# Expert layers: routing steps on VectorE in pieces of one tile, squares and result copies on ScalarE

## The chip, the core and the metric

The kernel runs on one core of a Trainium2 chip. The core's engines work side by side and wait for each other by semaphores: TensorE (PE, matrix products and transposes), VectorE (DVE), ScalarE (ACT), GpSimd (POOL, here mostly a source of indirect DMAs) and SyncE (SP, here the queue of plain DMAs). The metric is the device time of one execution in microseconds (us); less is better.

## What is computed

An attention block on 2048 tokens of 256 numbers, and then a feed-forward block with routed experts, run twice (`LOOPS` = 2). The change lies in the second:

```python
x = x + _L0_xattn_ref(_layernorm(x, axis=-1), ctx_1024, ...)
x = x + _L0_ffn_ref(_layernorm(x, axis=-1), norm_w, w_macro, w_micro, w1, w2)
...
for _ in range(LOOPS):
    zn = _rmsnorm(z, norm_w)
    x = zn.reshape(T, D)
    combine = _combine_weights(x, w_macro, w_micro)   # softmax, 2 of 4 groups, 1 of 2 experts in each
    h = jax.nn.silu(jnp.einsum('td,efd->tef', x, w1))
    y = jnp.einsum('tef,edf->ted', h, w2)
    mixed = jnp.einsum('ted,te->td', y, combine)
    z = z + mixed.reshape(B, S, D)
```

Each token so goes to two of eight experts (512 hidden units each), and the kernel computes only those two.

## The kernel before

The attention (`block1`, `block2`) is not touched. `block3` holds the feed-forward part. It treats the two halves of the batch (1024 tokens, `HT` = 8 groups of 128) in turn, twice: `PH` = 4 phases. A phase has `NTILE` = 23 tiles; a tile is up to 128 token copies of one expert. `ALL` = 92 tiles run one after the other.

**One tile n.** POOL gathers its token rows from `x_tokens` in DRAM to `xd[n % 4]` (`take_x`). PE turns them (`turn_x`, into `xb`), ACT rounds them (`high_x`, `xThi`), DVE takes the remainder (`low_x`, `xTlo`). PE multiplies with `w1` (`hidden`, 6 matmuls into `hb`), ACT applies Silu (`silu`, into `h`), PE turns that (`turn_h`, into `tb`), ACT and DVE split it (`high_h`, `low_h`), PE multiplies with `w2` (`outward`, 12 matmuls into `yb`), DVE copies `yb` to `yo` (`result`), and POOL scatters it to `y_tokens` in DRAM (`give_y`). There is one `yb` and one `xb`; `outward` n waits for `result` n-1, and `result` n for the scatter n-3.

**The order is written by hand**, for each engine a loop over n. PE in its pass n: `hidden` n, `turn_x` n+1, `turn_h` n-1, side items, `outward` n-2. ACT: `silu` n, functions, `high_x` n+1, `high_h` n-1, side. DVE: `low_x` n+1, `low_h` n-1, `result` n-2, side. POOL in its pass n: `take_x` n, then `give_y` n-`LAG`, which waits until result n-`LAG` is in `yo`; now and then one scaling (`scale_rest`). An engine works strictly in this order, so what waits holds all that stands behind it. `LAG` is 6 and `XB`, the number of `xd` buffers, 4.

**The side work** of phase ph prepares phase ph+1, spread over the tiles i by the constants `LN_AT`, `GATHER_AT`, `RMS_AT`, `X_AT` and `SLOTS_AT`. From i = 4 on DVE adds the expert results of the other half (`add_results`) and squares the sums (`squares`); at i = 7 and 8 stands the root of the mean square, whose Sqrt is on ACT; at 8 the scaling of eight groups (seven on DVE, the last on POOL); at 9 and 10 the transposes of `xn` on PE, at 11 the router's logits; at 12 the Exp; then on DVE `choose_groups` (13), `choose_experts` (14), `count` and `sort` (15, with the one-hot matrices `in_row` and `in_tile`), and at 16 the product of the one-hots on PE ("slots") and `rows_of_slots`, the lists for POOL's gathers and scatters. The first phase's preparation (ph = -1) runs ahead of all tiles; phase 0 prepares the other half with a LayerNorm in addition; phase 3 prepares nothing.

Of the kernel before, what the change touches and what calls it, by code (L numbers as in the profile page):

```python
# [23 lines left out]
ALU = mybir.AluOpType  # L24
ACT = mybir.ActivationFunctionType
# [5 lines left out]
P = 128  # L31
# [25 lines left out]
LN_AT, GATHER_AT, RMS_AT, X_AT = 4, 4, 8, 9  # L57
# [1295 lines left out]
def block3(nc, sem, ident, vkeep, x, ao_d, x1_d, xs_d, ys_d, proj_W, wrT, w1T, w2T, out):  # L1353
# [18 lines left out]
    SLOTS_AT = X_AT + 7  # L1372
    with ExitStack() as ctx:
# [75 lines left out]
        gathered, x1_added = sem("gathered"), sem("x1_added")  # L1449
# [26 lines left out]
        def low_part(eng, i):  # L1476
# [7 lines left out]
        in_tile, in_tile_t, in_tile_q = (onehots[:, NS * P + k * NS * NTILE:NS * P + (k + 1) * NS * NTILE].rearrange(  # L1484
            "p (s i) -> p s i", s=NS) for k in range(3))
# [82 lines left out]
        def _(pool):  # L1568
# [60 lines left out]
            LAG = 6  # L1629
            for n in range(ALL + LAG):  # L1630
                if n < ALL:
                    take_x(n)
                if n >= LAG:
                    give_y(n - LAG)
                ph, i = divmod(n, NTILE)
                if i == RMS_AT + 4 and ph + 1 < PH:
                    scale_rest(ph + 1)

        @block.tensor
        def _(pe):  # L1640
            def take(it):
                i = index[it]
                bank = misc[i % 2]
                if i >= 2:
                    pe.wait_ge(misc_free[i % 2], i // 2)
                kind, n = it[0:2]
                if kind in ("aoT", "x"):
                    _, _, c, q = it
                    if kind == "aoT" and n == 0:
                        pe.wait_ge(first_rows if q == 0 else rows_in, 16)  # L1650
                    elif kind == "aoT":
                        pe.wait_ge(rows_in, 16 * (n + 1))
                    else:
                        pe.wait_ge(xn_ready, HT + DVE_SCALES * n)
                        if n:
                            pe.wait_ge(pool_scaled, (HT - DVE_SCALES) * n)
                    for j in range(4):
                        last = nc.tensor.transpose(bank[:, j * P:(j + 1) * P], xn[:, 4 * q + j, c * P:(c + 1) * P],  # L1658
                                                   ident[:])
                elif kind == "proj":  # L1660
                    if it[2] == 0:
                        pe.wait_ge(small_in, 32)
                        for q in range(2):
                            wait_drained(pe, ("aoT", n, 1, q))
                    for j in range(2):
                        t = 2 * it[2] + j
                        for c in range(DC):
                            last = nc.tensor.matmul(bank[:, j * D:(j + 1) * D], xnT[:, c, t * P:(t + 1) * P],  # L1668
                                                    proj_w[:, c, :], start=(c == 0), stop=(c == DC - 1))
                elif kind == "logits":  # L1670
                    for q in range(2):
                        wait_drained(pe, ("x", n, 1, q))
                    for t in range(HT):
                        for c in range(DC):
                            last = nc.tensor.matmul(bank[:, t * NE12:(t + 1) * NE12], xnT[:, c, t * P:(t + 1) * P],  # L1675
                                                    wr[:, c, :], start=(c == 0), stop=(c == DC - 1))
                elif kind == "slots":
                    pe.wait_ge(flags_ready, n + 1)
                    for cols, flags in ((slice(0, NTILE), in_tile_t), (slice(NTILE, 2 * NTILE), in_tile_q)):
                        for j in range(NS):  # L1680
                            last = nc.tensor.matmul(bank[:, cols], in_row[:, j, :], flags[:, j, :], start=(j == 0),
                                                    stop=(j == NS - 1))
                else:
                    pe.wait_ge(chosen_ready, n + 1)

                    flags = chosen_b[:].rearrange("p t e -> p (t e)")
                    NF = HT * E
                    nc.tensor.matmul(bank[:, 0:NF], tri[:], flags, start=True, stop=False)
# [86 lines left out]
        def _(act):  # L1775
# [6 lines left out]
            def side(ph, i):  # L1782

                n = ph + 1
                for it in items_at(ph, i):
                    if it[0] in ("aoT", "x"):
# [9 lines left out]
                        act.wait_ge(misc_full, k + 1)  # L1796
                        drained(nc.scalar.copy(xnT[:, c, q * 512:(q + 1) * 512], misc[k % 2][:]), it)

            def functions(ph, i):

                n = ph + 1
                if n < B and i == LN_AT + 1:
                    act.wait_ge(ln_var, n + 1)
                    nc.scalar.activation(sd[:, 0, :], sd[:, 0, :], ACT.Sqrt).then_inc(ln_std, 1)
# [31 lines left out]
            for n in range(ALL + 1):  # L1836
# [10 lines left out]
                if n < ALL:  # L1847
                    side(*divmod(n, NTILE))

        @block.vector  # L1850
        def _(dve):
# [79 lines left out]
            def choose_groups(n):  # L1931
# [10 lines left out]

                other = p.unsqueeze(2).to_broadcast([P, HT, G, G])
# [8 lines left out]
            def choose_experts(n):  # L1952
# [7 lines left out]
                eng.tensor_copy(chosen_b[:], chosen[:]).then_inc(chosen_ready, 1)  # L1960
                s.link(eng.tensor_tensor(wg[:], sel[:], lg[:, :, 0:G], ALU.mult))
# [28 lines left out]
            def sort(n):  # L1990
# [39 lines left out]
            def weights_and_table(n):  # L2030
# [5 lines left out]

                s.link(eng.tensor_tensor(tcmp[:], tix[:], ends[0:1, :].unsqueeze(1).to_broadcast([1, NTILE, E]),
# [6 lines left out]
            def side(ph, i):  # L2044
# [6 lines left out]
                if n < B and i == LN_AT:  # L2051
                    dve.wait_ge(x1_ready, n + 1)
                    dve.wait_ge(dve_steps, s.n)
                    for t in range(HT):
                        s.mark(eng.bn_stats(st6[:, t, :], xn[:, t, :]))
                    dve.wait_ge(dve_steps, s.n)
                    for t in range(HT):
                        s.mark(eng.bn_aggr(mv[:, t, :], st6[:, t, :]))
                    dve.wait_ge(dve_steps, s.n)
                    s.mark(eng.tensor_copy(mm[:, :, 1], mv[:, :, 1]))  # L2060
                    root(0, ln_var, (1.0, LN_EPS))
                if n < B and i == LN_AT + 1:
# [4 lines left out]
                    for t in range(HT):  # L2067
# [59 lines left out]
            def result(n):  # L2127
                dve.wait_ge(y_full, n + 1)
                if n >= SL:
                    dve.wait_ge(y_out[n % SL], 16 * (n // SL))  # L2130
                eng.tensor_copy(yo[:, n % SL, :], yb[:]).then_inc(y_ready, 1)  # L2131

# [7 lines left out]
            for n in range(ALL + 2):  # L2140
# [5 lines left out]
                if n >= 2:  # L2146
                    result(n - 2)
# [45 lines left out]
```

## Time and profile before

| what | value |
|---|---|
| time, median of 3 runs (lowest, highest) | 1160.99 us (1160.0, 1193.33) |
| the profiled execution's own time | 1157.82 us |
| its span, first to last instruction | 1156.1 us |
| PE busy | 930.8 us, 81% of the span |
| DVE busy | 675.6 us, 58% |
| ACT busy | 385.6 us, 33% |
| POOL busy | 410.5 us, 36% |
| mean granted clock of PE | 0.852 |

The shares are averages over the whole span; the attention takes the first 620 us or so. The expert tiles run from 704.98 us to 1135 us. In rows of the trace, an arrow and a name in brackets at the end of a row tell how long the engine stood idle ahead of it and what ended that.

### The profile page before, as it was taken

What the parts mean: (1) busy time and instruction counts of PE and PEld (TensorE: products, weight loads), DVE (VectorE), ACT (ScalarE), POOL (GpSimd) and SP (SyncE); (2) the same over time, 40 slices, a digit from 0 to 9 for tenths busy, and PEclk for the clock granted to TensorE, in tenths of its full rate; (3) what the DMA queues carried; (4) which work ended last, traced back from release to release, by engine and by line L of the source; (5) the groups of instructions that cost most, each with busy time, mean ns of one, the idle gap of its engine ahead of it and who ended that gap; (6) DMA issues with size and microseconds to landing.
All of it is one profiled execution on the core that took longest, in us unless ns stands there. A gap on an engine that the chain in (4) does not pass through costs nothing. (4 is left out here: it accounts for less than half of the span.)

```text
span 1156.1 us, 17505 instructions
## 1 busy us (share of the span) xinstructions
PE 930.8 (81%) x5672; PEld 680.1 (59%) x5672; DVE 675.6 (58%) x1506; ACT 385.6 (33%) x623; POOL 410.5 (36%) x421
## 2 busy tenths in 40 slices
PE   4869088989998999899996136887979797979992
PEld 2555065556565655555554135776868686868992
DVE  6751766826595769474600955647483648465644
ACT  0413102423343334343453332442334233423330
POOL 5111633440246034501011703443553354336541
PEclk8768556977898989898987657998998899989996
DMA  7061180371365455625114721221232133213513
GB/s 255 37 146 37 72 213 10 123 190 44 93 179 140 101 128 152 186 52 153 34 34 171 274 78 33 92 79 47 75 127 83 44 108 115 96 47 111 183 69 128
DMA packets 84797, 125.39 MB, mean 108 GB/s; under 512 B 26467, under 2 KB 56934, under 8 KB 84582
## 3 DMA queue, kind: packets, MB, share of 16 engines
q1 hardware_dynamic: 75494, 99.96, 29.3%
q0 software_dynamic: 8832, 24.13, 6.1%
q8 instruction: 55, 0.90, 0.3%
q14 instruction: 32, 0.26, 0.1%
q10 hardware_dynamic: 384, 0.13, 0.0%
HBM read 82.62 MB, written 41.44 MB: 107 GB/s over the span
## 5 line engine op out<-in xcount | busy, mean ns | idle before, releaser
L1096 DVE TENSOR_REDUCE mx<-ring 128x1 f32<-128x512 f32 (+2 forms) x356 | 186.2, 552 | 114.3 <-PE ring L963 82.7
L895 ACT ACTIVATE Pt<-spair 128x1024 f32<-128x1024 f32 (+1 forms) x192 | 155.5, 811 | 257.5 <-PE spair L1002 204.7
L997 PE MATMUL spair<-Q,K 97*128 97x512 f32 (+3 forms) x384 | 169.8, 443 | 15.1 <-issue 12.5
L1609 POOL DMA_INDIRECT y_tokens<-yo,y_row x92 | 98.0, 1065 | 204.3 <-DVE yo L2131 194.8
L959 PE MATMUL ring<-K,Q 96*128 96x512 f32 (+2 forms) x356 | 139.7, 419 | 32.7 <-DMA Q<-q_parts_scratch 31.8
L998 PE MATMUL spair<-Q,K 96*128 96x512 f32 (+3 forms) x384 | 143.4, 373 | 0.0
L1816 ACT ACTIVATE h<-hb 128x512 f32<-128x512 f32 x92 | 55.0, 598 | 256.0 <-PE hb L1718 256.0
L1601 POOL DMA_INDIRECT xd<-x_tokens,x_row x92 | 100.4, 1091 | 55.0 <-issue 26.4
L959 PEld LDWEIGHTS ring<-K,Q 96*128 96x128 f32 x356 | 71.9, 209 | 78.3 <-DVE mx L1096 39.0
L2124 DVE TENSOR_TENSOR xTlo<-xb,xThi 128x256 fp32r<-128x256 f32 x92 | 38.9, 423 | 121.5 <-ACT xThi L1828 120.2
L997 PEld LDWEIGHTS spair<-Q,K 97*128 97x128 f32 x384 | 84.1, 219 | 37.6 <-ACT Pt L895 17.6
L1017 PE MATMUL pv<-Pt,vaug 128*32 128x512 f32 (+3 forms) x768 | 89.1, 542 | 0.0
L861 POOL TENSOR_TENSOR esum<-e 128x32 f32<-128x32 f32 x8 | 2.1, 264 | 232.5 <-ACT e L906 232.3
L1718 PE MATMUL hb<-w1hi,xThi 128*128 x184 | 64.1, 431 | 24.2 <-DVE xTlo L2124 23.2
L998 PEld LDWEIGHTS spair<-Q,K 96*128 96x128 f32 x384 | 81.4, 212 | 3.0
L1740 PE MATMUL yb<-w2hi,hThi 128*128 x368 | 69.9, 314 | 2.4 <-DVE yo L2131 1.0
L2119 DVE TENSOR_TENSOR hTlo<-tb,hThi 128x512 fp32r<-128x512 f32 x92 | 63.4, 689 | 12.9 <-ACT hThi L1822 9.0
L1002 PE MATMUL spair<-mask_k,identb 128*128 128x130 bf16 (+2 forms) x288 | 70.5, 245 | 0.0
L2131 DVE COPY yo<-yb 128x256 f32<-128x256 f32 x92 | 38.8, 422 | 42.3 <-PE yb L1740 41.7
L963 PE MATMUL ring<-mask_q,identb 128*128 128x130 bf16 (+2 forms) x268 | 63.0, 235 | 0.0
L1740 PE MATMUL yb<-w2lo,hThi 128*128 x368 | 61.5, 291 | 0.0
L1740 PE MATMUL yb<-w2hi,hTlo 128*128 x368 | 61.5, 291 | 0.0
(324 smaller groups left out, 1749.9 us busy)
## 6 DMA issues: line engine op xcount, KB each, us to landing
K<-k_parts_scratch SPq DMA_DIRECT2D x64, 192.0 KB, 5.1
Q<-q_parts_scratch SPq DMA_DIRECT2D x64, 192.0 KB, 5.4
Q<-q_parts_scratch SPq DMA_DIRECT2D x128, 96.0 KB, 2.8
yg<-y_tokens SPq DMA_DIRECT2D x32, 256.0 KB, 2.9
q_parts_scratch<-qhi SPq DMA_DIRECT2D x8, 768.0 KB, 3.8
q_parts_scratch<-qlo SPq DMA_DIRECT2D x8, 768.0 KB, 4.0
w1lo<-in_w1T SPq DMA_DIRECT2D x8, 512.0 KB, 9.5
w2lo<-in_w2T SPq DMA_DIRECT2D x8, 512.0 KB, 9.7
```

The lines of the kernel that those rows point to most:

```text
L895: nc.scalar.activation(Pt[:, n % 2, 2 * pair:2 * pair + 2, off:QB], spair[pair][:, :, off:QB], ACT.Exp).then_inc(p_ready, 1)
L959: last = nc.tensor.matmul(bank[:, 0:hi - lo], Q1[0:MROW, slot, qt * P:(qt + 1) * P], K[0:MROW, slot, lo:hi], start=True, stop=not masked)
L997: nc.tensor.matmul(bank[:, o:QB], K[:, slot, keys], Q1[:, slot, q0:q1], start=True, stop=False)
L998: last = nc.tensor.matmul(bank[:, o:QB], K[0:MROW, slot, keys], Q2[:, qb, h, o:QB], start=False, stop=not masked)
L1002: last = nc.tensor.matmul(bank[:, a:b_], identb[:], mask_k[:, ma - kt * P:mb - kt * P], start=False, stop=True)
L1017: last = nc.tensor.matmul(pv[32 * h:32 * h + 32, off:QB], vaug[:, c0:c0 + 32], Pt[:, n % 2, h, off:QB], start=(kt == 0), stop=(kt == (qb + ...
L1096: nc.vector.tensor_reduce(mx[:, h, col:col + 1], bank[:, 0:width], X, ALU.max).then_inc(ring_free, 1)
L1601: pool.indirect_dma_start(xd[:, n % XB, :], None, xs_d[ph % B], at, bounds_check=T - 1).then_inc(xd_in[n % XB], 16)
L1609: pool.indirect_dma_start(ys_d[ph % B], at, yo[:, n % SL, :], None, bounds_check=2 * T + NTILE * P - 1).then_inc(y_out[n % SL], 16)
L1718: last = nc.tensor.matmul(hb[n % 2][:], xT[a][:, n % 2, c * P:(c + 1) * P], w1[b_][:, c, bass.ds(at, F)], start=(m == 0), stop=(m == 3 * D ...
L1740: last = nc.tensor.matmul(yb[:], hT[a][:, n % 2, f * P:(f + 1) * P], w2[b_][:, f, bass.ds(at, D)], start=(m == 0), stop=(m == 3 * FC - 1))
L2119: eng.tensor_tensor(hT[1][:, n % 2, :], tb[n % 2][:], hT[0][:, n % 2, :].bitcast(F32), ALU.subtract).then_inc(hlo_done, 1)
```

## The change

- The side work on DVE is cut into pieces of one tile each, which now reach from tile 4 to tile 22: the logits' part starts one tile later (`X_AT` 10), `rank_groups`, `place_rows`, `place_tiles`, `expert_table`, `combine_weights` and `slot_weights` are parts of former functions, the scaling is done in two tiles, the LayerNorm in halves. The slots come at tile 20 in place of 16, and the combine weights only after them.
- `result` moves from DVE to ACT, behind ACT's side work. Six of eight squares move to ACT (one instruction each, with the sum in it), in tiles 5 to 7; DVE keeps the last two.
- The product of the one-hots is 16 matmuls of 46 columns in place of 32 of 23.
- On POOL `LAG` is 4, and `scale_rest` stands ahead of `give_y`, one tile earlier.

```diff
-LN_AT, GATHER_AT, RMS_AT, X_AT = 4, 4, 8, 9
+LN_AT, GATHER_AT, RMS_AT, X_AT = 4, 4, 8, 10
...
     HI_AT = {1: (0,), 3: (1, 2), 4: (3, 4), 7: (5, 6, 7, 8), 10: (9, 10, 11), 12: (12, 13, 14, 15)}
     DVE_SCALES = 7
     XB, SL = 4, 3
-    SLOTS_AT = X_AT + 7
+    SLOTS_AT = X_AT + 10
...
-            LAG = 6
+            LAG = 4
             for n in range(ALL + LAG):
                 if n < ALL:
                     take_x(n)
+                ph, i = divmod(n, NTILE)
+                if i == RMS_AT + 3 and ph + 1 < PH:
+                    scale_rest(ph + 1)
                 if n >= LAG:
                     give_y(n - LAG)
-                ph, i = divmod(n, NTILE)
-                if i == RMS_AT + 4 and ph + 1 < PH:
-                    scale_rest(ph + 1)
...
                 elif kind == "slots":
                     pe.wait_ge(flags_ready, n + 1)
-                    for cols, flags in ((slice(0, NTILE), in_tile_t), (slice(NTILE, 2 * NTILE), in_tile_q)):
-                        for j in range(NS):
-                            last = nc.tensor.matmul(bank[:, cols], in_row[:, j, :], flags[:, j, :], start=(j == 0),
-                                                    stop=(j == NS - 1))
+                    for j in range(NS):
+                        last = nc.tensor.matmul(bank[:, 0:2 * NTILE], in_row[:, j, :], in_tile_tq[:, j, :],
+                                                start=(j == 0), stop=(j == NS - 1))
...
+            def squares(n, t):
+
+                act.wait_ge(gathered, 2 * (HT * (n - B) + t + 2))
+                act.wait_ge(misc_full, index[("slots", n - 1)] + 1)
+                rows = xnT[:].rearrange("p c q -> p (c q)").rearrange("p (t d) -> p t d", d=D)
+                for j in (t, t + 1):
+                    nc.scalar.activation(rows[:, j, :], z[:, (n % B) * HT + j, :], ACT.Square,
+                                         accum_out=mv[:, j, 1:2]).then_inc(squared, 1)
+
+            def result(n):
+                act.wait_ge(y_full, n + 1)
+                if n >= SL:
+                    act.wait_ge(y_out[n % SL], 16 * (n // SL))
+                nc.scalar.copy(yo[:, n % SL, :], yb[:]).then_inc(y_ready, 1)
...
-                    side(*divmod(n, NTILE))
+                    ph, i = divmod(n, NTILE)
+                    side(ph, i)
+                    if B <= ph + 1 < PH and 0 <= i - GATHER_AT - 1 < 3:
+                        squares(ph + 1, 2 * (i - GATHER_AT - 1))
+                if n >= 2:
+                    result(n - 2)
...
-                if B <= n < PH and 0 <= i - GATHER_AT < 4:
-                    dve.wait_ge(gathered, 2 * HT * (n - B) + 4 * (i - GATHER_AT + 1))
-                    if i == GATHER_AT:
-                        dve.wait_ge(misc_full, index[("slots", n - 1)] + 1)
-                    squares(n, 2 * (i - GATHER_AT))
+                if B <= n < PH and i == GATHER_AT + 3:
+                    dve.wait_ge(gathered, 2 * HT * (n - B + 1))
+                    dve.wait_ge(misc_full, index[("slots", n - 1)] + 1)
+                    squares(n, HT - 2)
                 if n < PH and i == RMS_AT - 1:
                     dve.wait_ge(dve_steps, s.n)
+                    if n >= B:
+                        dve.wait_ge(squared, 3 * HT // 4 * (n - B + 1))
                     root(1, rms_var, (1.0 if n < B else 1.0 / D, RMS_EPS))
...
-                    for t in range(DVE_SCALES if n else HT):
+                if n < PH and 0 <= i - RMS_AT < 2:
+                    for t in (range(0, 3), range(3, DVE_SCALES if n else HT))[i - RMS_AT]:
                         eng.scalar_tensor_tensor(xn[:, t, :], z[:, b * HT + t, :], sd[:, 1, t:t + 1], norm_w, ALU.mult,
                                                  ALU.mult).then_inc(xn_ready, 1)
                 if n < PH and i == X_AT + 2:
                     less_maximum(n)
+                if n < PH and i == X_AT + 3:
+                    choose_groups(n)
                 if n < PH and i == X_AT + 4:
-                    choose_groups(n)
+                    rank_groups()
                 if n < PH and i == X_AT + 5:
                     choose_experts(n)
                 if n < PH and i == X_AT + 6:
                     count(n)
-                if n < PH and i == X_AT + 6:
+                if n < PH and i == X_AT + 7:
                     sort(n)
+                if n < PH and i == X_AT + 8:
+                    place_rows()
+                if n < PH and i == X_AT + 9:
+                    place_tiles()
                 if n < PH and i == SLOTS_AT:
-                    weights_and_table(n)
+                    expert_table(n)
                     rows_of_slots(n)
+                if n < PH and i == SLOTS_AT + 1:
+                    combine_weights()
+                if n < PH and i == SLOTS_AT + 2:
+                    slot_weights(n)
...
-                if n >= 2:
-                    result(n - 2)
```

The first place is POOL at the start of the tile loop (`xd` is the gather, `y_tokens` the scatter). Before:

```order
181 L1601 DMA xd<-x_tokens,x_row 128x256 [waits xs_out0,rows_ready]
182 L1601 DMA xd<-x_tokens,x_row 128x256 x3
183 L1601 DMA xd<-x_tokens,x_row 128x256 [waits x_turned] x3
184 L1609 DMA y_tokens<-yo,y_row 4992x256 [waits y_ready]
185 L1601 DMA xd<-x_tokens,x_row 128x256 [waits x_turned]
186 L1609 DMA y_tokens<-yo,y_row 4992x256 [waits y_ready]
```

And now, at the same place of POOL's queue:

```order
181 L1601 DMA xd<-x_tokens,x_row 128x256 [waits xs_out0,rows_ready]
182 L1601 DMA xd<-x_tokens,x_row 128x256 x3
183 L1601 DMA xd<-x_tokens,x_row 128x256 [waits x_turned]
184 L1609 DMA y_tokens<-yo,y_row 4992x256 [waits y_ready]
185 L1601 DMA xd<-x_tokens,x_row 128x256 [waits x_turned]
186 L1609 DMA y_tokens<-yo,y_row 4992x256 [waits y_ready]
```

Seven gathers stood ahead of the first scatter, now five; from there on both alternate. The second place is DVE in phase 1, tiles 5 and 6, and the third DVE from the counts on. Before, tiles 5 and 6:

```order
732 L2124 TENSOR_TENSOR xTlo<-xb,xThi 128x256
733 L2119 TENSOR_TENSOR hTlo<-tb,hThi 128x512
734 L2131 COPY yo<-yb 128x256
735 L1906 SCALAR_TENSOR_TENSOR z<-yg,wt,z 128x256 x4
736 L1913 TENSOR_TENSOR xnT<-z 128x512
737 L1914 TENSOR_REDUCE mv<-xnT 128x2
```

And now on DVE, the same tiles:

```order
711 L2178 TENSOR_TENSOR xTlo<-xb,xThi 128x256
712 L2173 TENSOR_TENSOR hTlo<-tb,hThi 128x512
713 L1927 SCALAR_TENSOR_TENSOR z<-yg,wt,z 128x256 x4
714 L2178 TENSOR_TENSOR xTlo<-xb,xThi 128x256
715 L2173 TENSOR_TENSOR hTlo<-tb,hThi 128x512
```

The copy, the square and the sum have left DVE; they stand on ACT between `hThi` and the next Silu. From the end of `sort` on, DVE before:

```order
678 L2006 TENSOR_SCALAR tile_of<-idx 128x16
679 L2007 TENSOR_TENSOR xnT<-rows_iota,row_in 128x2048
680 L2009 TENSOR_TENSOR xnT<-tiles_iota,tile_of 128x368
681 L2011 TENSOR_SCALAR xnT<-xnT,token_in 128x368
682 L2012 TENSOR_TENSOR xnT<-xnT,token_tile 128x368
683 L2124 TENSOR_TENSOR xTlo<-xb,xThi 128x256
```

And now on DVE, from the same step:

```order
786 L2034 TENSOR_SCALAR tile_of<-idx 128x16
787 L2178 TENSOR_TENSOR xTlo<-xb,xThi 128x256
788 L2173 TENSOR_TENSOR hTlo<-tb,hThi 128x512
789 L2038 TENSOR_TENSOR xnT<-rows_iota,row_in 128x2048
790 L2178 TENSOR_TENSOR xTlo<-xb,xThi 128x256
791 L2173 TENSOR_TENSOR hTlo<-tb,hThi 128x512
792 L2043 TENSOR_TENSOR xnT<-tiles_iota,tile_of 128x368
```

Each piece is now followed by a tile's `xTlo` and `hTlo`, which stood behind all of them.

## Rows read from the trace of the kernel before

**Rows 1.** Busy time by phase: stretch, length, busy us by engine (instructions), clock, DMA share, GB/s.

```profile
704.98:824.62 119.64, 101.65 (x668) 89.95 (x669) 66.12 (x190) 43.38 (x85) 47.85 (x47) 0.93 0.20 67
824.62:937.01 112.39, 94.60 (x648) 84.52 (x649) 67.36 (x175) 39.06 (x79) 50.85 (x49) 0.92 0.25 83
937.01:1049.56 112.55, 94.73 (x648) 84.66 (x649) 67.45 (x175) 38.85 (x79) 50.69 (x49) 0.92 0.28 92
1049.56:1126.82 77.26, 77.19 (x529) 69.87 (x529) 42.15 (x82) 29.75 (x66) 43.59 (x41) 1.00 0.38 126
```

**Rows 2.** The same (PE, PEld, DVE, ACT, POOL), tiles 18, 6, 9, 16, 22.

```profile
918.23:921.72 3.49, 3.49 (x26) 3.16 (x25) 1.55 (x4) 1.35 (x3) 1.75 (x2) 1.00 0.22 75
846.66:851.20 4.54, 3.73 (x24) 3.23 (x25) 4.40 (x10) 1.36 (x3) 2.36 (x2) 1.00 0.52 168
...
861.32:870.80 9.48, 6.04 (x32) 5.42 (x33) 6.42 (x16) 3.60 (x6) 3.94 (x4) 0.84 0.34 114
...
900.99:914.09 13.10, 6.04 (x56) 5.43 (x57) 9.19 (x30) 1.35 (x3) 2.07 (x2) 0.67 0.07 24
932.18:937.01 4.83, 3.63 (x26) 3.07 (x25) 2.15 (x5) 1.45 (x3) 2.55 (x4) 1.00 0.23 70
```

**Rows 3.** Timeline of DVE, phase 1: start us, busy us, instruction.

```profile
842.73 1.91 DVE L1906 SCALAR_TENSOR_TENSOR z<-yg,wt,z 128x256 f32<-128x256 f32 x4
...
846.00 0.42 DVE L2124 TENSOR_TENSOR xTlo<-xb,xThi 128x256 fp32r<-128x256 f32 x1
...
863.21 3.77 DVE L2098 SCALAR_TENSOR_TENSOR xn<-z,sd,vkeep 128x256 f32<-128x256 f32 x7
```

**Rows 4.** Timeline of DVE, counts, sort and one-hots of phase 1.

```profile
901.58 0.21 DVE L1982 TENSOR_TENSOR fits<-misc,thr 128x64 f32<-128x64 f32 x1
...
904.08 0.22 DVE L1995 TENSOR_TENSOR place<-base,misc 128x64 f32<-128x64 f32 x1
...
906.38 2.29 DVE L2007 TENSOR_TENSOR xnT<-rows_iota,row_in 128x2048 bf16<-128x2048 int32 x1
...
910.06 0.42 DVE L2124 TENSOR_TENSOR xTlo<-xb,xThi 128x256 fp32r<-128x256 f32 x1
```

**Rows 5.** Timeline of all engines, undisturbed tiles of phase 1.

```profile
919.63 0.38 PE L1704 MATMUL xb<-ident,xd 128*128 128x128 f32 x2
...
919.83 0.60 ACT L1816 ACTIVATE h<-hb 128x512 f32<-128x512 f32 x1 [2.12 <-PE hb L1718]
...
921.92 0.42 DVE L2131 COPY yo<-yb 128x256 f32<-128x256 f32 x1
...
923.16 1.03 POOL L1609 DMA_INDIRECT y_tokens<-yo,y_row  x1 [1.12 <-DVE yo L2131]
...
924.49 1.04 POOL L1601 DMA_INDIRECT xd<-x_tokens,x_row  x1 [0.30 <-issue]
```

**Rows 6.** The chain that ended last: start us, us, what.

```profile
877.53 3.48 PE misc L1675 x32
...
910.12 1.01 PE misc L1681 x32
```

**Rows 7.** Timeline of all engines, the root and scaling of phase 1.

```profile
858.09 1.28 ACT L1807 ACT_TABLE_LOAD   x1
...
864.04 1.06 POOL L1622 TENSOR_SCALAR xn<-z,sd 128x256 f32<-128x256 f32 x1
```

**Rows 8.** Timeline of all engines, the first phase's preparation and first gather.

```profile
671.68 2.94 ACT L1780 CAST w2hi<-w2lo 128x1024 fp32r<-128x1024 f32 x3
...
698.50 1.36 POOL L1601 DMA_INDIRECT xd<-x_tokens,x_row  x1 [23.35 <-DVE x_row L2028]
...
701.63 0.69 PE L1704 MATMUL xb<-ident,xd 128*128 128x128 f32 x2 [5.63 <-DMA xd<-x_tokens,x_row]
```

**Rows 9.** DMA issues, us to landing: from 915 to 935, and from 1050 to 1110.

```profile
y_tokens<-yo,y_row POOLq DMA_INDIRECT x6, 2.4
...
y_tokens<-yo,y_row POOLq DMA_INDIRECT x17, 3.4
```

More of the change, by code:

```diff
@@ L1448, in block3 @@
         xs_out = [sem(f"xs_out{b}") for b in range(B)]
-        gathered, x1_added = sem("gathered"), sem("x1_added")
+        gathered, x1_added, squared = sem("gathered"), sem("x1_added"), sem("squared")
         xd_in = [sem(f"xd_in{i}") for i in range(XB)]
@@ L1483, in block3 @@
         in_row = onehots[:, 0:NS * P].rearrange("p (s r) -> p s r", s=NS)
-        in_tile, in_tile_t, in_tile_q = (onehots[:, NS * P + k * NS * NTILE:NS * P + (k + 1) * NS * NTILE].rearrange(
-            "p (s i) -> p s i", s=NS) for k in range(3))
+        in_tile = onehots[:, NS * P:NS * (P + NTILE)].rearrange("p (s i) -> p s i", s=NS)
+        in_tile_tq = onehots[:, NS * (P + NTILE):NS * (P + 3 * NTILE)].rearrange("p (s i) -> p s i", s=NS)
         norm_w = vkeep[:, VEC["norm_w"][0]:VEC["norm_w"][1]]
@@ L1796, in side @@
                         act.wait_ge(misc_full, k + 1)
+                        if first_use and n >= B:
+                            act.wait_ge(squared, 3 * HT // 4 * (n - B + 1))
                         drained(nc.scalar.copy(xnT[:, c, q * 512:(q + 1) * 512], misc[k % 2][:]), it)
+            def squares(n, t):
[10 more added lines that the diff above has]
+                nc.scalar.copy(yo[:, n % SL, :], yb[:]).then_inc(y_ready, 1)
             def functions(ph, i):
                 n = ph + 1
-                if n < B and i == LN_AT + 1:
+                if n < B and i == LN_AT + 2:
                     act.wait_ge(ln_var, n + 1)
@@ L1835, in _ @@
             high_x(0)
-            for n in range(ALL + 1):
+            for n in range(ALL + 2):
                 if n < ALL:
@@ L1941, in choose_groups, with rank_groups @@
                                          ALU.mult))
+            def rank_groups():
+                p = lg[:, :, 0:G]
                 other = p.unsqueeze(2).to_broadcast([P, HT, G, G])
@@ L1960, in choose_experts, with combine_weights @@
                 eng.tensor_copy(chosen_b[:], chosen[:]).then_inc(chosen_ready, 1)
+            def combine_weights():
+                pairs = lg[:, :, G:NE12].rearrange("p t (g m) -> p t g m", m=2)
                 s.link(eng.tensor_tensor(wg[:], sel[:], lg[:, :, 0:G], ALU.mult))
@@ L2004, in sort, with place_rows, place_tiles @@
                 flat = idx[:].rearrange("p w t -> p (w t)")
-                s.mark(eng.tensor_scalar(row_in[:], flat, P - 1, None, ALU.bitwise_and))
+                s.link(eng.tensor_scalar(row_in[:], flat, P - 1, None, ALU.bitwise_and))
                 s.link(eng.tensor_scalar(tile_of[:], flat, 7, None, ALU.logical_shift_right))
+            def place_rows():
                 s.mark(eng.tensor_tensor(in_row, rows_iota[:].unsqueeze(1).to_broadcast([P, NS, P]),
                                          row_in[:].unsqueeze(2).to_broadcast([P, NS, P]), ALU.is_equal))
+            def place_tiles():
                 s.link(eng.tensor_tensor(in_tile, tiles_iota[:].unsqueeze(1).to_broadcast([P, NS, NTILE]),
                                          tile_of[:].unsqueeze(2).to_broadcast([P, NS, NTILE]), ALU.is_equal))
-                s.mark(eng.tensor_scalar(in_tile_q, in_tile, token_in[:, 0:1], None, ALU.mult))
-                s.link(eng.tensor_tensor(in_tile_t, in_tile, token_tile[:].unsqueeze(2).to_broadcast([P, NS, NTILE]),
+                s.mark(eng.tensor_scalar(in_tile_tq[:, :, NTILE:2 * NTILE], in_tile, token_in[:, 0:1], None, ALU.mult))
+                s.link(eng.tensor_tensor(in_tile_tq[:, :, 0:NTILE], in_tile, token_tile[:].unsqueeze(2).to_broadcast([P, NS, NTILE]),
                                          ALU.mult))
@@ L2028, in rows_of_slots, with slot_weights @@
                 eng.tensor_scalar(x_row[:, b], y_row[:, b], T - 1, None, ALU.bitwise_and).then_inc(rows_ready, 1)
-            def weights_and_table(n):
+            def slot_weights(n):
                 b = n % B
@@ L2035, in weights_and_table, with expert_table @@
                     s.link(eng.tensor_reduce(wt[:, b, w, :].unsqueeze(2), scratch[:], X, ALU.add))
+            def expert_table(n):
+                b = n % B
                 s.link(eng.tensor_tensor(tcmp[:], tix[:], ends[0:1, :].unsqueeze(1).to_broadcast([1, NTILE, E]),
@@ L2053, in side @@
                     dve.wait_ge(dve_steps, s.n)
-                    for t in range(HT):
+                if n < B and 0 <= i - LN_AT < 2:
+                    first = HT // 2 * (i - LN_AT)
+                    for t in range(first, first + HT // 2):
                         s.mark(eng.bn_stats(st6[:, t, :], xn[:, t, :]))
                     dve.wait_ge(dve_steps, s.n)
-                    for t in range(HT):
+                    for t in range(first, first + HT // 2):
                         s.mark(eng.bn_aggr(mv[:, t, :], st6[:, t, :]))
+                if n < B and i == LN_AT + 1:
                     dve.wait_ge(dve_steps, s.n)
@@ L2061, in side @@
                     root(0, ln_var, (1.0, LN_EPS))
-                if n < B and i == LN_AT + 1:
+                if n < B and i == LN_AT + 2:
                     root_end(0, ln_std, n + 1)
@@ L2066, in side @@
                     s.mark(eng.tensor_tensor(mv[:, :, 1], mv[:, :, 1], sd[:, 0, :], ALU.mult))
-                    for t in range(HT):
+                if n < B and 0 <= i - LN_AT - 2 < 2:
+                    first = HT // 2 * (i - LN_AT - 2)
+                    for t in range(first, first + HT // 2):
                         zt = z[:, b * HT + t, :]
@@ L2125, in low_x @@
                                   ALU.subtract).then_inc(xlo_done, 1)
[L2127 to L2131, printed above, removed]
             dve.wait_ge(consts, 1)
@@ L2139, in _ @@
             low_x(0)
-            for n in range(ALL + 2):
+            for n in range(ALL + 1):
                 first_next = (n + 1) % NTILE == 0
```

## The prediction

> **What bounds the kernel now.** I looked at the shares of the engines first: TensorE (PE) is the busiest, but that is an average over parts with different limits. The change touches only the last part, so I cut it into its four expert phases of 23 tiles, each from its first `hidden` to the next one's [rows 1]: phase 0 takes 119.64 us, phases 1 and 2 take 112.39 and 112.55, phase 3, of which the row holds 22 tiles, 77.26. Phase 3 carries no routing: 77.26 / 22 = 3.51 us a tile, PE busy in 77.19 of it. A tile without side work lasts 3.49 [rows 2]. At that pace 23 tiles are 80.3 us, so routing costs 39 us in phase 0 and 32 in each of phases 1 and 2: some 104 us, less what PE itself must do, could be won.
>
> The same view by single tiles of phase 1 [rows 2] tells what holds PE. Tile 6 lasts 4.54 with VectorE (DVE) busy in 4.40: DVE is the bound. The side work runs from 842.73, where `add` (1.91) starts, through a square and a sum to 846.00, where the next `xTlo` starts [rows 3]: 3.27 us. Tile 9 lasts 9.48, PE busy in 6.04, since its transposes wait for seven scalings of 3.77 in one go [rows 3]. Tile 16 lasts 13.10, PE again busy in 6.04 and at 0.67 of full clock: in it DVE runs `count`, `sort` and the one-hots from 901.58 to 910.06 [rows 4] while PE waits for the flags.
>
> In a bare tile DVE is busy 1.55 of 3.49 and ScalarE (ACT) 1.35 [rows 2]; GpSimd (POOL) scatters one result and gathers one tile of tokens, 1.03 and 1.04 with 0.30 between [rows 5].
>
> **What the pieces save.** Beside side work of 3.27 DVE needs 4.54 - 3.27 = 1.27 a tile; without `yo`, 0.42 long [rows 5] of which some 0.08 overlaps, 0.93. So side work up to 3.49 - 0.93 = 2.56 costs PE nothing. The pieces by [rows 4]: `count` 2.5, `sort` 2.3, `place_rows` 2.29, `place_tiles` 1.4; `add` 1.91 and the scalings, 3/7 and 4/7 of 3.77 [rows 3], fit too. Only tile 7 (add, square, sum, root: 3.27 and about 0.5) doesn't, nor do the tiles with a square root.
>
> What stays, over a bare tile, in phase 1: the transposes of `xn` in tiles 10 and 11, 1.05 each (eight; four times the `xb` pair's 0.38 [rows 5] is 1.5 and counts the overlap twice), and 0.7 more in tile 10, as the second scaling ends late; logits 3.48 in tile 12 [rows 6] and 0.8 for a low-clock stretch behind them (tile 9 shows 0.84 and tile 16 0.67 [rows 2]; 0 to 1.6); counts 0.65; the slots, 32 matmuls in 1.01 [rows 6], now 16 wider ones: 0.5 (0 to 1.01); the turn of the phase, 4.83 for tile 22 [rows 2]. The Sqrt of tile 8 needs a table load of 1.28 [rows 7], behind which `xThi` queues, and its root now comes late: tile 8 about 4.95, tile 9 about 4.05; the Exp tile 4.76.
>
> Six squares go to ACT, in pairs ahead of `result`. No row has this form: between 0.42 (`yo`, as wide) and 0.60 (Silu, twice as wide) each [rows 5]; I take 0.5. A pair then ends 0.5 us after `yb` is full and delays the result, and what is queued behind it, by about 0.3. The compiled order has 23 table loads in both kernels, so Square adds none. Behind `result` on ACT stands the next Silu, whose input is 1.6 us away: hidden. The root's new wait on DVE, for the last pair, is over when DVE's own square is.
>
> **What it costs: the gather.** `LAG` 6 becomes 4, so POOL issues the gather of tile n+1 behind the scatter of result n-4, no longer of n-6. I follow it through [rows 5]. Let hidden n-1 start at 921.72, where outward n-4 has ended. The scatter is issued at 923.16 (+1.44), the gather at 924.49 (+2.77). Before, this gather was for transposes at 3 x 3.49 + 1.40 = +11.87. Now they are those of `turn_x` n+1, which PE reaches at 3.49 + 1.40 = +4.89. The gather takes L from issue to landing. The kernel's first: issued 698.50, PE released at 701.63, 3.13 with an issue of 1.36 [rows 8]; with the usual 1.04 [rows 5] that is L = 2.81. It lands at +5.58, 0.7 late. From `turn_x` to the next hidden are 2.09 (919.63 to 921.72), so two tiles take at least 2.77 + 2.81 + 2.09 = 7.67, and 7.75 with a part of PE's weight load, which no longer runs ahead: **3.87 a tile in place of 3.49**. Side work on PE covers it (the tile behind a long one is 3.49), but two in a row never take less than 7.75. Bounds: with L = 2.4, as the scatters land in a quiet stretch [rows 9], 3.63; with L = 3.13 and 0.24 of weight load 4.12. I take 2.81, the same instruction.
>
> The Trainium skill (DMA: Bandwidth & Descriptors, the fit for software-descriptor DMAs in the section on the two cost components) gives 2.0 us plus bytes / 436e3, for 128 KB an estimate of 2.3 us, and by it a tile would take 3.6. The first gather's row says 3.13 here, and the row decides.
>
> Traffic lengthens L. In the first 60 us of phase 3 (`residual_scratch` read back, `yg` read, output written) scatters land after 3.4 in place of 2.4 [rows 9]; so far a gather had two tiles more and nobody waited. I add 5 us in phase 3, where half of each 1.0 counts in some ten tiles, 3 in phases 1 and 2 each and 1 in phase 0 (0 to twice that).
>
> POOL's scaling (1.06 [rows 7] and a product) now stands ahead of a scatter, which it makes some 0.5 late; the transposes of tiles 10 and 11 hide that, and without them it would be 0.5 a phase.
>
> **The start.** Ahead of the first tile ACT now has `w2hi` x3, 2.94 us [rows 8], between the two pairs of `xnT` copies. The logits begin 2.2 later, and DVE waits for counts and slots where it used to compute weights, 0.9: hidden 0 starts 3 us later.
>
> **Sum.** Phase 1: tiles 0 to 4 19.1 (five of 3.87, the first shorter); 5 to 7 12.15 (4.05 with the squares); 8 4.95; 9 4.05; 10 5.2; 11 4.55; 12 6.97; 13 4.76; 14 to 19 23.25 (three pairs of 7.75, which cover the counts); 20 4.65; 21 and 22 8.3; together 97.9. With traffic 3 and clock 0.8: 101.7, 10.7 below 112.39; both phases -21.5. Phase 0: tiles 0 to 3 four bare ones, two `proj` items of 3.48 (as many columns as the transposes and logits) and one pair of transposes, 22.1; 4 to 9, with LayerNorm in halves and two roots, 25.4; 10 to 22 as in phase 1 57.7; traffic 1: 106.2, so -13.4. Phase 3: 11 pairs of 7.75 and 5: 90.2, so +12.9. Start +3. The tail stays, as results go out as they come. Sum -19. The profiled execution took 1157.8 (a span of 1156.1 and 1.7 around it), so 1139; the median of the runs shown, 1161, lies 3 above it: **1142 us**.
>
> **Rivals.**
> - *The gather stays hidden* (L near 2.1). Then 3.87 is 3.49 in some 70 tiles, 27 us, and 9 of the 12 of traffic go: 1106. For it: the pieces then bring all they promise. Against it: both rows of indirect DMAs, 2.4 and 3.13. Chance 0.2.
> - *Slower than before.* Place: `turn_x`, late in every phase. It decides from 19 / 70 = 0.27 a tile more, an average L of 2.81 + 0.54 = 3.35, where the scatters of phase 3 are already. With L = 3.6 in 70 tiles: 1142 + 28 = 1170; for over 2% slower (1184) it takes L = 4.0. Against it: phases 1 and 2 have less traffic. Chance 0.15.
> - *The stalls stay*: `xTlo` stays late, since hand-overs between engines fill the 2.56. Half of the some 50 us that the pieces bring in phases 0 to 2 would be lost, about 1165. Against it: DVE's side work starts ahead of `yb`'s end now. Chance 0.1.
> - My forecast 0.55, its own range 1125 to 1160 (70 tiles at 3.63 or at 4.12).
>
> Two per cent, 23 us, is about what a measurement of this kernel tells from no change; faster is below 1138. Of the forecast's 0.55 some 0.24 lie below that, with the first rival 0.44; above 1184 lie 0.06; 0.5 remain. The range goes from the first rival to just short of the slower one: 1106 to 1166.
>
> **What would show it.** Right: in nearly every tile of phase 3 PE's `xb` waits for DMA `xd`, pitch near 3.87, the phase near 90 us; phases 1 and 2 near 102; the long waits for flags and scalings gone. Wrong: phase 3 still at 77 (gather hidden); `xTlo` waits in tiles 5 to 7 (pieces too long); `yb` waiting for ACT's `yo` (squares dearer than 0.6).

## The result, and the profile after

The changed kernel takes 1171.76 us (median of 9, 1166.25 to 1194.09) beside 1160.99 for the kernel before: a ratio of 1.0109, 95% interval 1.0068 to 1.015. In a second series (e1) it was 1166.19 beside 1164.56, ratio 1.0028, 0.9987 to 1.0069. So the change brings nothing, or costs about 1%; the forecast was 1142 and a range that ended at 1166. Of each kernel's executions some are disturbed, longer and at a lower clock: medians here are of all of them, ratios and intervals of the undisturbed ones alone, and the profiles of the first series, e5, e9 and e10 are of disturbed ones.

In the first profile of the changed kernel the attention part alone was 22 us longer than in the kernel before; the rows here are therefore of e1, the same kernel again. The expert part begins with the load of `xn`; this is its row in the chain of work that ended last (start us, us, what), and the span from the page:

```profile
span 1161.9 us, 17412 instructions
...
PE 947.3 (82%) x5608; PEld 676.3 (58%) x5608; DVE 630.8 (54%) x1402; ACT 428.8 (37%) x739; POOL 408.1 (35%) x421
```

```profile
624.47 4.85 DMA xn<-attn_scratch
```

I call span less this start the expert part: 1161.9 - 624.5 = 537.4 us here, 544.0 in the first profile, 534.9 before (1156.1 - 621.2). It is what all kernels below are compared by, since the attention ahead of it, which nobody edits, took between 618 and 647 us in the profiled executions. It comes from one execution of each kernel, and the same kernel gave 537.4 and 544.0, so a difference of less than some 7 us says little by itself. Busy time by phase of the changed kernel, which answers to [rows 1]:

```profile
708.22:817.70 109.48, 100.56 (x652) 86.56 (x653) 57.74 (x167) 51.56 (x106) 43.70 (x42) 0.98 0.20 68
817.70:923.85 106.15, 96.77 (x632) 81.78 (x633) 54.20 (x147) 50.77 (x114) 49.91 (x48) 0.98 0.27 88
923.85:1035.72 111.87, 100.20 (x633) 84.52 (x633) 54.15 (x147) 51.15 (x114) 50.65 (x48) 0.95 0.28 92
1035.72:1133.81 98.09, 88.06 (x528) 71.93 (x529) 34.37 (x64) 39.63 (x88) 45.53 (x43) 0.98 0.31 102
```

Phase 0 is 10.2 us shorter, phase 1 6.2 and phase 2 0.7, and phase 3, which had hardly a stall (PE busy 77.19 of 77.26 us), is 20.8 longer. The granted clock went up in phases 0 to 2, from 0.92 or 0.93 to 0.95 to 0.98, and down in phase 3, from 1.00 to 0.98. Who PE waits for over these four phases (us in total, times, longest), before and then now:

```profile
PE hb L1718 <- DVE xTlo L2124: 23.2, 25, 2.7
PE misc L1681 <- DVEq L2014: 20.4, 3, 6.8
PE misc L1658 <- DVE xn L2098: 10.4, 3, 3.5
```

```profile
PE xb L1703 <- DMA xd<-x_tokens,x_row: 19.3, 24, 3.1
PE hb L1717 <- DVE xTlo L2178: 17.4, 12, 6.4
PE hb L1717 <- issue: 3.0, 8, 0.7
PE yb L1739 <- issue: 2.1, 10, 0.3
```

The waits for flags and scalings are gone, as the pieces promise. In their place PE waits 24 times for a gather. Its timeline in phase 3, a stretch with little other DMA traffic (answers to [rows 5]; `hb` is the start of a hidden):

```profile
1083.08 0.73 PE L1717 MATMUL hb<-w1hi,xThi 128*128 x2
1083.08 0.37 ACT L1813 COPY yo<-yb 128x256 f32<-128x256 f32 x1 [1.24 <-PE yb L1739]
...
1084.27 1.03 POOL L1609 DMA_INDIRECT y_tokens<-yo,y_row  x1 [2.06 <-ACT yo L1813]
...
1085.60 1.05 POOL L1601 DMA_INDIRECT xd<-x_tokens,x_row  x1 [0.30 <-issue]
...
1086.83 0.72 PE L1717 MATMUL hb<-w1hi,xThi 128*128 x2
...
1088.98 0.44 PE L1703 MATMUL xb<-ident,xd 128*128 128x128 f32 x2 [0.49 <-DMA xd<-x_tokens,x_row]
...
1090.06 0.76 PE L1739 MATMUL yb<-w2hi,hThi 128*128 x4 [0.20 <-issue]
...
1091.79 0.72 PE L1717 MATMUL hb<-w1hi,xThi 128*128 x2
```

Two tiles take 8.71 us, 1083.08 to 1091.79: the gather is issued at +2.52, PE is released 3.38 later, and from there it is 2.81 to the next hidden. Earlier in the phase, under the traffic of the residual and the output, the same pair of rows stands further apart, 7.01 (the DMA engines are busy 0.87 of this time, and 0.24 of the 3.38 above):

```profile
1063.78 1.05 POOL L1601 DMA_INDIRECT xd<-x_tokens,x_row  x1 [0.31 <-issue]
...
1070.79 0.44 PE L1703 MATMUL xb<-ident,xd 128*128 128x128 f32 x2 [3.15 <-DMA xd<-x_tokens,x_row]
```

### The profile page after: what moved, and what is told of

It reads as the page before. It is cut to its first block and busy times, and to the rows that moved or that the text cites. A ratio compares the mean times of both kernels' runs of the same rounds, so it can differ in the third digit from the quotient of the medians.

```text
span 1187.6 us, 17412 instructions
## 1 busy us (share of the span) xinstructions
PE 964.7 (81%) x5608; PEld 688.7 (58%) x5608; DVE 635.2 (53%) x1402; ACT 427.7 (36%) x739; POOL 408.3 (34%) x421
## 5 line engine op out<-in xcount | busy, mean ns | idle before, releaser
L997 PE MATMUL spair<-Q,K 97*128 97x512 f32 (+3 forms) x384 | 173.3, 452 | 14.8 <-issue 12.1
L959 PE MATMUL ring<-K,Q 96*128 96x512 f32 (+2 forms) x356 | 146.2, 437 | 37.4 <-DMA Q<-q_parts_scratch 36.5
L998 PE MATMUL spair<-Q,K 96*128 96x512 f32 (+3 forms) x384 | 146.3, 381 | 0.0
L959 PEld LDWEIGHTS ring<-K,Q 96*128 96x128 f32 x356 | 76.0, 221 | 85.6 <-DVE mx L1096 40.3
L1717 PE MATMUL hb<-w1hi,xThi 128*128 x184 | 67.0, 446 | 22.0 <-DVE xTlo L2178 16.9
L1813 ACT COPY yo<-yb 128x256 f32<-128x256 f32 x92 | 34.4, 374 | 99.4 <-PE yb L1739 99.2
L1739 PEld LDWEIGHTS yb<-w2hi,hThi 128*128 128x128 f32 x368 | 52.2, 190 | 14.3 <-issue 13.3
```

The lines of the kernel that those rows point to most:

```text
L959: last = nc.tensor.matmul(bank[:, 0:hi - lo], Q1[0:MROW, slot, qt * P:(qt + 1) * P], K[0:MROW, slot, lo:hi], start=True, stop=not masked)
L997: nc.tensor.matmul(bank[:, o:QB], K[:, slot, keys], Q1[:, slot, q0:q1], start=True, stop=False)
L998: last = nc.tensor.matmul(bank[:, o:QB], K[0:MROW, slot, keys], Q2[:, qb, h, o:QB], start=False, stop=not masked)
L1717: last = nc.tensor.matmul(hb[n % 2][:], xT[a][:, n % 2, c * P:(c + 1) * P], w1[b_][:, c, bass.ds(at, F)], start=(m == 0), stop=(m == 3 * D ...
L1739: last = nc.tensor.matmul(yb[:], hT[a][:, n % 2, f * P:(f + 1) * P], w2[b_][:, f, bass.ds(at, D)], start=(m == 0), stop=(m == 3 * FC - 1))
```

## The experiments

Theory A: the gather, issued two tiles later by `LAG` 4, eats what the pieces save. Theory B: the pieces and the moves to ACT save little themselves. Each ratio is to the kernel before in the same series.

**e1, the changed kernel again.** No edit.

> The changed kernel once more, for rows of an undisturbed execution and as a neighbour of the next three on the same chip. Both theories expect 1166 to 1172 us. From its trace: phases 0 to 2 near 110 us each, phase 3 (22 tiles) near 97 instead of 77.

1166.19 us, ratio 1.0028 (0.9987 to 1.0069); phase 3 98.09.

**e2, POOL's loop as before.**

```diff
-            LAG = 4
+            LAG = 6
...
-                ph, i = divmod(n, NTILE)
-                if i == RMS_AT + 3 and ph + 1 < PH:
-                    scale_rest(ph + 1)
                 if n >= LAG:
                     give_y(n - LAG)
+                ph, i = divmod(n, NTILE)
+                if i == RMS_AT + 4 and ph + 1 < PH:
+                    scale_rest(ph + 1)
```

> The changed kernel with POOL's loop as before: LAG 6, and the scaling behind the scatter, one tile later. Theory A, the late gather eats what the pieces save: phase 3 is back at 77 us for 22 tiles, PE waits for no gather, phases 1 and 2 fall by some 12 us each to 96 to 98, and the time to 1110 to 1125 us. Theory B, the pieces themselves save little since hand-overs to ScalarE (squares, result) hold PE: phase 3 falls, but phases 1 and 2 stay above 105, and the time is 1145 us or more.

1105.15 us, ratio 0.9515 (0.9454 to 0.9577): 61 us less than e1 in the same series, and 52 less in the expert part (485.4 against 537.4). Busy time by phase:

```profile
710.92:814.25 103.33, 97.67 (x653) 86.64 (x653) 57.59 (x167) 50.63 (x106) 44.34 (x43) 0.97 0.21 72
814.25:909.54 95.29, 90.52 (x632) 81.06 (x633) 53.98 (x147) 49.24 (x114) 50.53 (x49) 0.98 0.29 98
909.54:1004.86 95.32, 90.20 (x633) 80.92 (x633) 54.12 (x147) 49.23 (x114) 50.39 (x49) 0.98 0.33 109
1004.86:1082.31 77.45, 77.37 (x529) 69.83 (x529) 34.05 (x63) 37.57 (x87) 46.31 (x43) 1.00 0.38 130
```

Phase 3 is back at 77.45, phases 1 and 2 are at 95.3, 17 us under the kernel before. For PE no wait for a gather is left over all four phases:

```profile
PE hb L1717 <- DVE xTlo L2178: 18.6, 12, 6.3
PE hb L1717 <- issue: 2.0, 3, 0.7
PE yb L1739 <- issue: 0.4, 2, 0.3
```

Theory B falls. The gather waits listed for e1 are only 19.3 us of the 52 that `LAG` 4 costs; the rest must lie in what follows them, or in waits too short to be listed.

**e3, one tile of lead.** `LAG = 5` in place of 4 in the changed kernel.

> The changed kernel with LAG 5 alone: the gather is issued one tile, about 3.5 us, earlier. Theory A: it was late by 0.7 to 2.5 us in quiet stretches, so one tile of lead hides it except under traffic: phase 3 at 77 to 80 us and the time within 5 us of the kernel with LAG 6. If gathers of 6 us and more decide, it stands halfway between LAG 4 and LAG 6. Theory B: as for LAG 6.

1109.99 us, ratio 0.957 (0.949 to 0.965), expert part 492.4 against 485.4 with 6. One tile of lead is enough save under traffic: phase 3 takes 81.29, with one tile of 7.43.

**e4, the late gather alone.** The kernel before, with

```diff
-            LAG = 6
+            LAG = 4
...
+                ph, i = divmod(n, NTILE)
+                if i == RMS_AT + 2 and ph + 1 < PH:
+                    scale_rest(ph + 1)
                 if n >= LAG:
                     give_y(n - LAG)
-                ph, i = divmod(n, NTILE)
-                if i == RMS_AT + 4 and ph + 1 < PH:
-                    scale_rest(ph + 1)
```

> The kernel before with LAG 4 alone (the scaling on POOL moved ahead of the scatter and two tiles earlier, without which it would not run). Theory A: phase 3 goes from 77 to about 97 us, each quiet tile of phases 0 to 2 (some ten a phase) from 3.49 to 4.2, in all 35 to 45 us more: 1195 to 1205 us. Theory B: the lead of the gather is of little weight, under 10 us more: 1165 to 1170 us.

1214.26 us, ratio 1.0377 (1.0296 to 1.0458); the expert part grows from 534.9 to 587.6, by 53 us, more than the 35 to 45 expected. The cost of `LAG` 4 is seen from both sides: 53 us on the kernel before, 52 (485.4 to 537.4) on the changed one.

**e5, one read of the expert's number a tile**, at `LAG` 4. I asked why it is 2.81 us from the waited gather to the next hidden, when in [rows 5] it is 2.09. PE reads the expert's number from a table twice a tile, ahead of `hidden` and ahead of `outward`, and in its queue the second read stood behind the wait.

```diff
-            def outward(n, e):
+            def outward(n, at):
...
-                at = pe.snap(e * D)
...
+            outs = {}
...
-                    hidden(n, expert_of(n))
+                    e = expert_of(n)
+                    outs[n] = pe.snap(e * D)
+                    hidden(n, e)
...
-                    outward(n - 2, expert_of(n - 2))
+                    outward(n - 2, outs.pop(n - 2))
```

> The changed kernel (LAG 4) with one edit on PE: the expert's number is read from the table once a tile, ahead of hidden, and kept for outward two passes later; before, outward reads it again, and that read stands in PE's queue behind the wait for the gather. Theory R, restart: where PE has waited for the gather, turn_x to the next hidden takes 2.8 us instead of 2.09, since the read and the instructions behind it are taken up only after the wait; without the read it falls to about 2.3, some 45 late tiles give 20 us, phase 3 goes from 98 to about 92 and the time from 1166 to 1145 us. Rival: the 0.7 us lie in the matmuls or in hTlo, and the time stays at 1160 to 1168.

1153.49 us, ratio 0.9856 (0.9799 to 0.9912), expert part 523.2, 14 less than e1. The timeline of PE in phase 3:

```profile
1107.85 0.44 PE L1703 MATMUL xb<-ident,xd 128*128 128x128 f32 x2 [0.41 <-DMA xd<-x_tokens,x_row]
1108.12 0.60 PE L1728 MATMUL tb<-ident,h 128*128 128x128 f32 x4
1108.48 0.73 PE L1738 MATMUL yb<-w2hi,hThi 128*128 x4
...
1109.99 0.65 PE L1717 MATMUL hb<-w1hi,xThi 128*128 x2
```

From the released transposes to the next hidden are now 2.14 us. That holds for nearly all waits in tiles without side work on PE: 2.13 to 2.23 us in 21 of 22 of them, where e1 has 2.70 to 2.96 in 15 of 17. The waits of PE in phase 3 name no "issue" ahead of `yb` any more, where e1 has five; for the gather itself PE waits longer, as it comes earlier (e5, then e1):

```profile
PE xb L1703 <- DMA xd<-x_tokens,x_row: 11.3, 10, 2.2
PE hb L1717 <- DVE xTlo L2180: 1.2, 1, 1.2
PE hb L1717 <- issue: 0.2, 1, 0.2
```

```profile
PE xb L1703 <- DMA xd<-x_tokens,x_row: 7.3, 8, 3.1
PE hb L1717 <- DVE xTlo L2178: 1.1, 1, 1.1
PE yb L1739 <- issue: 1.1, 5, 0.3
PE hb L1717 <- issue: 0.2, 1, 0.2
```

Phase 3 takes 91.97, where I had expected 92. The whole gained 13 us by the medians, and 1.7%, the expected 20, by the ratios (1.0028 and 0.9856).

**e6, result back on DVE**, at `LAG` 6: taken out of ACT's loop and put behind `low_h` in DVE's.

```diff
-                if n >= 2:
-                    result(n - 2)
...
                     low_h(n - 1)
+                if n >= 2:
+                    result(n - 2)
```

> The changed kernel with POOL's loop as before (LAG 6) and result back on DVE behind hTlo. Theory A: a tile's side work on DVE may then be 2.22 instead of 2.56 us, so count, sort, place_rows, combine_weights and the scalings, 2.3 to 2.6 us each, come to the bound: 1 to 2 us a phase, 1108 to 1112 us against 1105. Rival: result on DVE is as good, since all pieces have slack: 1103 to 1107.

1128.54 us, ratio 0.9736 (0.9668 to 0.9803), expert part 499.1: the move of `result` is worth 14 us there (23 by the medians, of two series). That is more than the 3 to 7 expected. Tiles with a scaling or a piece above 2.2 us gain 0.2 to 0.5 each; phase 0 alone, 110.1 against 103.3, holds half of it, 3.1 of that in its tiles 12 and 13, where the clock fell to 0.80. So part of the 14 is the clock's.

**e7 and e12, squares back on DVE**, at `LAG` 6, the same kernel twice: `squares(n, 2 * (i - GATHER_AT))` in DVE's tiles 4 to 7 and no squares on ACT.

> The changed kernel with POOL's loop as before (LAG 6) and all squares back on DVE, in tiles 4 to 7. Theory A: side work 3.27 us plus 0.93 makes 4.2 us in tiles 5 to 7 of phases 1 and 2 instead of 3.49: 2 to 3 us a phase, 1109 to 1112 us. Rival: no difference, 1103 to 1107.

> The kernel of e7 once more. Its expert part was 486 us, as with the squares on ScalarE, but its time 20 us longer, all of it ahead of the expert part, in code that no edit touches, at a lower clock. If that is a matter of the execution, the time now is near 1107; if it belongs to this program, near 1125 again.

1125.49 and 1121.27 us, ratios 0.9678 (0.9607 to 0.975) and 0.9686 (0.9593 to 0.9779). The expert part is 486.2 and 486.8, only 1 us above e2: tiles 5 to 7 are at 4.05 to 4.37 us instead of 3.49, but tiles 12 and 13, at full clock in these two profiles, take some 1.5 less. The rest of the 16 to 20 us lies ahead of the expert part, in the attention. It came again, so it seems to belong to the program; yet between 200 and 500 us its granted clock was 0.78 to 0.88 in e7 and 0.90 to 0.91 in e12. What causes it stays open.

**e8, the casts of the start**, at `LAG` 6: in `HI_AT` key 11 in place of 10.

> The changed kernel with POOL's loop as before (LAG 6), and in the first preparation the three w2hi casts on ScalarE stand behind the second pair of xnT copies (key 11 in place of 10). Theory: the logits ahead of the first tile start 2.2 us earlier, as in the kernel before, and so does hidden 0: 1103 us against 1105. Rival: the casts are needed by the low parts and nothing is won.

1107.12 us, ratio 0.9545 (0.9485 to 0.9604). From the load of `xn` to hidden 0 it takes 85.8 us, in e2 86.1: nothing won.

**e9, the three edits of e2, e5 and e8 together.**

> The changed kernel with three edits: POOL's loop as before (LAG 6), the w2hi casts behind the second pair of xnT copies, and one read of the expert's number a tile. With theory R (a wait ahead of the read costs 0.64 us more) the stalls that are left, tiles 8, 10 and 13 of three phases, each lose half a microsecond: 4 to 6 us under the kernel with the first two edits, about 1101 us. Rival: these stalls come ahead of hidden, where the read is still made, and nothing is won: 1105 to 1107.

1104.27 us, ratio 0.9525 (0.9462 to 0.9588), expert part 478.2, the lowest, 5 under e8, which alone would say little; but the tiles show where it comes from. Tile 10 of phase 1 takes 4.68 in place of 5.50, the counts' and slots' tiles 3.98 and 3.96 in place of 4.48 and 4.49 (e8). In the time of the whole kernel e2, e8 and e9 cannot be told apart.

**e10, the pieces alone**, at `LAG` 6: result and squares both back on DVE, the edits of e6 and e7.

> The changed kernel with POOL's loop as before (LAG 6), and both result and the squares back on DVE: the pieces alone. From the first load of the expert part to the end, which is 535 us in the kernel before and 485 with LAG 6: theory A, the two moves add up (14 us for result, 1 for the squares alone), and with both on DVE tiles 5 to 7 are at 4.5 us again: 504 us, some 30 of the 50 us being the pieces'. Rival: without the moves the pieces do not fit, and less than 15 us are left: 520 or more.

1133.11 us, ratio 0.9714 (0.9617 to 0.9811), expert part 508.1.

**e11, the moves alone**: the kernel before with result and six squares on ACT, as in the diff of the change, nothing split.

> The kernel before (LAG 6, side work unsplit) with result and six squares on ScalarE: the moves alone. Theory A: tiles 5 to 7 fall from 4.5 to 3.5 us in phases 1 and 2, tile 16 stays at 13 us and tile 9 at 9: 7 to 12 us less, an expert part of about 525 us. Rival: tile 16 shortens as well, as result no longer waits behind DVE's one-hots and PE runs on: 515 us or less.

1145.63 us, ratio 0.9845 (0.9793 to 0.9897), expert part 523.6. By the expert parts, of the 49.5 us of e2 the pieces alone bring 26.8 and the moves alone 11.3, and the other 11 come only together. By the ratios of the whole it is 4.9% against 2.9% and 1.6%, which leaves 5 us. So that pieces and moves are each worth something is shown, and how much comes only together is not.

## Why the prediction was wrong

**The step that failed is one term of the gather's sum**: "From `turn_x` to the next hidden are 2.09 (919.63 to 921.72), so two tiles take at least 2.77 + 2.81 + 2.09 = 7.67, and 7.75 with a part of PE's weight load". The 2.09 is from a tile in which PE never waited. After a wait it is 2.81. e5 took the second read of the expert's number away and measured 2.14, and with it the last pairs of phase 3 are 7.75 and 7.70, the forecast's figure. That the read begins only when the wait ends is the reading that fits; no row shows the inside of PE's queue. The other two terms partly offset each other: the gather is issued at +2.52 and not +2.77 (ACT copies `yb` at once), and PE is released 2.77, 2.94, 2.95, 3.38 and 3.89 us after it in the five quiet pairs, 3.2 in the mean and not 2.81. Together 2.52 + 3.2 + 2.81 is 8.5 for two tiles; the pairs of e1 from 1083.08 on last 8.0 to 9.2 us.

The phases show how far this goes (us; 22 tiles in phase 3):

| phase | forecast | e1, two reads | e5, one read |
|---|---|---|---|
| 0 | 106.2 | 109.5 | 107.4 |
| 1 | 101.7 | 106.2 | 101.7 |
| 2 | 101.7 | 111.9 | 110.1 |
| 3 | 90.2 | 98.1 | 92.0 |

With one read phases 0, 1 and 3 come out within 2 us of the forecast, as sums. Each had some traffic in it, 12 us in all. Traffic did delay gathers: five releases in e1 came 5.2 to 7.0 us after the issue, with the DMA engines busy 0.70 to 0.87 of that time, and PE waited 9.3 us for these five. Nothing here says that the 12 was much too little.

**The second miss is phase 2**, and mostly its tile 12, the one with the logits. These are its rows in e1, in e2, and the later part of it in e1:

```profile
978.03:991.08 13.05, 11.09 (x59) 10.48 (x58) 2.10 (x7) 1.93 (x4) 2.07 (x2) 0.70 0.33 109
956.31:963.86 7.55, 7.55 (x59) 7.22 (x57) 2.10 (x7) 1.72 (x4) 2.07 (x2) 0.93 0.59 187
984.10:990.00 5.90, 5.90 (x28) 5.90 (x29) 0.99 (x5) 0.00 (x0) 0.00 (x0) 0.50 0.01 3
```

Of the 5.5 us between e1 and e2 PE waits 1.96 for the gather and is busy 3.54 longer, at a granted clock that fell to 0.50, the lower of its two levels (1.2 GHz), after stalls of 1.27 and 1.96 us. The forecast had 0.8 for a low clock and at most 1.6. In e5 the tile lasts 14.12 at 0.69, in the first profile 10.83 at 0.83. Whether late gathers bring the clock down is open: with `LAG` 6 tile 12 of phases 1 and 2 lasts 7.05 to 9.12 us, the longest at 0.75 without any gather wait.

Together, phase 3 rose by 20.8 (forecast 12.9), and `LAG` 4 costs 52 us in the expert part; the forecast's own figures (27 + 12, the gap to its first rival) made it 36 to 39. Between e5 and e9, with one read each (and in e9 the edit of e8, which won nothing), it is 45, of which 17 lie in phase 2.

Point by point otherwise:
- The pieces: 2.56 us of free side work was right, by the tiles. In e2 tiles 1 to 7 of phase 1 are 3.49 or 3.50, 14, 15 and 17 to 19 3.48 to 3.57; tile 8 5.15 (4.95 said), 9 3.68 (4.05), 10 5.55 (5.2), 11 4.43 (4.55). 16, with the counts, takes 4.61 where 0.65 over a bare tile was said. Low clock behind the logits is dearer than the 0.8: tiles 12 and 13 take 13.4 together, in e12, where the clock stayed up, 11.8.
- The squares: 0.42 and 0.19 to read the sum, two of them in 0.91 of ACT's time (850.16 to 851.07) where 1.0 was taken; the expert part has 17 table loads with them and without:

```profile
850.16 0.42 ACT L1806 ACTIVATE xnT<-z 128x256 f32<-128x256 f32 x1
850.48 0.19 ACT L1806 ACTIVATION_READ_ACCUMULATOR xnT<-z 128x1 f32 x1
850.58 0.41 ACT L1806 ACTIVATE xnT<-z 128x256 f32<-128x256 f32 x1
850.88 0.19 ACT L1806 ACTIVATION_READ_ACCUMULATOR xnT<-z 128x1 f32 x1
```

- The start: +3 said; 83.8 us from load to hidden 0 in both kernels in e1 and before, 87.5 in the first profile. e8 shows that the casts are not what sets it.
- The first rival, the gather hidden, was priced at 1106 us; e2, which hides it, took 1105.15. That it agrees so well is in part luck: the expert part is 49.5 us shorter than before, where the rival's sum said 55 for the whole, and the rest comes from the attention, which nobody edited.
- The second rival, slower than before, with a chance of 0.15, is nearest to what happened, and its place, `turn_x`, was right. Its condition was a tile dearer than 3.87 by more than 0.27 us, which the quiet tiles of phase 3 were in the mean, with 4.2. Its reason was a longer landing alone, 3.35 in the mean; there the release came 3.2 after the issue, and the larger part of the miss came from the 2.09, a price taken from a tile in which PE had not waited.
- By the fit of the Trainium skill (DMA: Bandwidth & Descriptors, the anatomy of one DMA on the gpsimd path) a gather would have taken an estimated 2.3 us and a tile 3.6. The trace disagrees here: 2.8 to 3.9 from issue to release, 4.0 and more a tile.

## What to carry to other kernels

Count the lead of a prefetch in stages: issue time plus landing against the time at which the consumer gets there, and with spare for traffic. A queue that issues a prefetch behind an output's completion is as late as that output: one tile of lead more (`LAG` 5) was worth 56 us here, 45 of them in the expert part. And price what follows a stall from a row in which the engine did stall.

## What the runs showed of the hardware

A wait in PE's queue costs more than its length if a register read stands behind it: 2.81 us against 2.14 for the same matmuls, 0.67 us a stall. Where no wait is ahead, the second read costs nothing that shows (a bare tile is 3.49 with it in e8 and without it in e9). An indirect gather of 128 rows of 1 KB releases its consumer 2.8 to 3.9 us after its issue where the queues are quiet, and 7.01 in phase 3 with the DMA engines busy 0.87 of the time; but a busy share does not settle it, as at 0.71 one took 3.28. And the same logits' tile took 7.05 us at a granted clock of 1.00 (e12, phase 1) and 13.05 at 0.70 (e1, phase 2), 1.96 of it a wait.
